# Token tiles of one batch (112 rows) turned into seven flat tiles of 128 tokens, with other orders in the last attention steps

**Profiler page.** One profiled execution on the slowest core, in us unless ns is written; L12 is line 12 of the kernel. 1 busy time (PEld: TensorE's weight loads), 2 busy tenths in 40 slices (PEclk: granted clock), 3 DMA queues, 4 the chain that ended last, 5 costly groups with the idle time before them and its releaser, 6 DMA issues.

```text
span 768.4 us, 12409 instructions
## 1 busy us (share of the span) xinstructions
PE 747.4 (97%) x4631; PEld 628.8 (82%) x4631; DVE 496.2 (65%) x788; ACT 381.8 (50%) x960; POOL 497.1 (65%) x408
## 2 busy tenths in 40 slices
PE   5999999999999999999999999999999999999998
PEld 4879887777778766778889898898898898898986
DVE  3678666768777789758736646548348357366463
ACT  4633677778787789556233424334134233334220
POOL 2764358788888767619397956947857668659500
PEclk9999999999999999999999999999999999999999
DMA  9821011011010111170012122031111111111102
GB/s 284 303 75 42 1 42 42 2 42 43 2 43 1 57 56 56 39 220 4 1 55 59 52 88 77 1 110 56 52 59 55 55 55 56 55 60 50 55 1 96
DMA packets 21531, 48.09 MB, mean 63 GB/s; under 512 B 2032, under 2 KB 3568, under 8 KB 20960
## 3 DMA queue, kind: packets, MB, share of 16 engines
q1 hardware_dynamic: 21472, 47.31, 18.4%
HBM read 43.61 MB, written 1.84 MB: 59 GB/s over the span
## 4 chain that ended last, share of the span: by engine, by line
PE 80%; DVE 10%; ACT 3%; SPq 2%; issue 2%; DMA 2%; DVEq 0%; ACTq 0%
PE ps L307 24%; PE ps L309 22%; PE ps L308 22%; PE ps L629 4%; PE ps L612 3%; PE ps L645 2%; DVE tmp L1590 2%; DMA wv_raw<-in_wvT 2%; DVE blk L1595 2%; ACT prob L981 1%; SPq L362 1%; DVE h_lo L1223 1%; DVE u L1590 1%; SPq L361 1%; DVE nmax L1407 0%
## 5 line engine op out<-in xcount | busy, mean ns | idle before, releaser
L1813 POOL TENSOR_TENSOR prob<-prob,prec 112x1028 f32<-112x1028 f32 x64 | 91.4, 1450 | 33.3 <-DVE prec L1412 32.5
L1915 POOL TENSOR_TENSOR w_res<-w_raw,w_hi 128x512 fp32r<-128x512 f32 x56 | 90.7, 1631 | 32.1 <-ACT w_hi L842 31.5
L981 ACT ACTIVATE prob<-ps,nmax 112x257 f32<-112x257 f32 (+1 forms) x256 | 103.3, 431 | 14.7 <-DVE nmax L1407 14.4
L307 PE MATMUL ps<-ed_hi,h_hi 128*128 128x512 f32 x224 | 88.0, 393 | 1.1 <-DVE h_lo L1223 0.9
L1606 DVE SCALAR_TENSOR_TENSOR acc<-ps,wtok,acc 128x512 f32<-128x512 f32 x56 | 41.7, 748 | 72.8 <-PE ps L309 72.7
L308 PE MATMUL ps<-ed_lo,h_hi 128*128 128x512 f32 x224 | 87.2, 390 | 0.0
L309 PE MATMUL ps<-ed_hi,h_lo 128*128 128x512 f32 x224 | 87.2, 389 | 0.0
L308 PE MATMUL ps<-t_lo,w_hi 128*128 128x448 f32 x224 | 82.0, 366 | 0.0
L307 PE MATMUL ps<-t_hi,w_hi 128*128 128x448 f32 x224 | 81.9, 365 | 0.0
L1824 POOL TENSOR_TENSOR ed_lo<-ed_raw,ed_hi 128x512 fp32r<-128x512 f32 x32 | 40.8, 1306 | 53.4 <-ACT ed_hi L842 53.4
L1173 ACT ACTIVATE blk<-blk 128x896 f32<-128x896 f32 x28 | 26.7, 954 | 90.7 <-DVE blk L1590 90.7
(11 more groups left out here) (286 smaller groups left out, 2044.8 us busy)
## 6 DMA issues: line engine op xcount, KB each, us to landing
ed_raw<-in_wd SPq DMA_DIRECT2D x8, 1024.0 KB, 5.4
w_raw<-in_wg SPq DMA_DIRECT2D x7, 1024.0 KB, 5.5
w_raw<-in_wu SPq DMA_DIRECT2D x7, 1024.0 KB, 5.5
ctx_raw<-in_ctxT SPq DMA_DIRECT2D x8, 768.0 KB, 4.6
txt_raw<-in_ctx_txt SPq DMA_DIRECT2D x2, 944.0 KB, 6.8
X<-in_x SPq DMA_DIRECT2D x1, 1792.0 KB, 14.6
out<-acc SPq DMA_DIRECT2D x7, 256.0 KB, 2.0
wk_raw<-in_wkT SPq DMA_DIRECT2D x2, 512.0 KB, 5.4
```

What stands on the lines that cost most here:

```text
L307: pe.matmul(o, wh, xh, start=first, stop=False)
L981: act.activation(prob[g][:, r, k0:k1], ps[0:S, r, k0:k1], ACT.Exp, bias=nmax[:, g, r, kind:kind + 1], accum_out=psums[:, g, r, kind:kind + ...
L1813: pool.tensor_tensor(p, p, prec[:, g, :, kind:kind + 1].to_broadcast([S, R, k1 - k0]), ALU.mult)\
L1915: pool.tensor_tensor(results[u][i], sources[u][i], f(w_hi[u][i][:]), ALU.subtract).then_inc(w_lo_done[u], 1)
```

**Old kernel.**

- device time, median of 3 (lowest to highest): 770.77 us (770.46 to 771.46)
- profiled execution: its time / its span: 770.44 us / 768.4 us
- TensorE busy: 747.4 us, 97% of the span
- GpSimd / VectorE / ScalarE busy: 497.1 / 496.2 / 381.8 us
- granted TensorE clock: full in all 40 slices of the span
- chain of work that ended last: PE 80%, DVE 10%, ACT 3%, rest below 3% each

**Computes.**

```python
x = x + attn(_layernorm(x), Wq, Wkv, Wo, bo)              # S = 112, window 64 and global 64: every pair is masked
x = x + xattn(_layernorm(x), ctx_2048, ...)               # 16 heads of 32
x = x + ffn(_layernorm(x), Wg, Wu, Wd, Wr, temperature)   # 8 experts, all computed
return x

def xattn(x, context, ...):
    q = rms_norm(linear(x, q_w, q_b), norm_q_w)
    k = rms_norm(linear(ctx_txt, k_w, k_b), norm_k_w); v = linear(ctx_txt, v_w, v_b)            # 118 rows
    k_img = rms_norm(linear(ctx_img, k_img_w, k_img_b), norm_k_img_w); v_img = linear(ctx_img, v_img_w, v_img_b)  # 257 rows
    return linear(attention(q, k, v) + attention(q, k_img, v_img), o_w, o_b)

def ffn(x, Wg, Wu, Wd, Wr, temperature):
    weights = golden_weights(sigmoid(x @ Wr / temperature))     # tokens x 8
    h = silu(einsum('btd,edf->betf', x, Wg)) * einsum('btd,edf->betf', x, Wu)
    return einsum('bte,betd->btd', weights, einsum('betf,efd->betd', h, Wd))
```

**Patch.** X, its statistics, `xn1`, `xn2`, `ot` and the rows of the output projection are held as seven tiles of 128 flat tokens instead of eight of 112. The selecting matrices of the first attention are made for tokens that cross from one batch to the next within a tile. The transposed rows of the first norm are copied out in eight pieces, since the two halves of 448 tokens cut tile 3. Tile j of the projection waits for the last batch that it touches. In `STEPS` the next to last step has no projection any more, and the two last ones hold one transpose each. From step 26 on the third transpose of the probabilities comes ahead of `t2`. On ScalarE the normalising of `xn2` is ahead of the weight splits, the copy of a step's first keys is behind the first head's exponentials, and VectorE makes the sums for the second half's experts in another order. The sums of squares of the second half of q are multiplied a step sooner.

The diff, without the allocations and slices that only go from `S` and `B` to `P` and `NT`:

```diff
-QSTEP = 9
-BIAS_STEPS = (2, 6, 10, 11, 14, 15, 18, 19)
+QSTEP = 8
+BIAS_STEPS = (2, 6, 10, 11, 14, 15, 18)
...
 STEPS += [((u, B - 1), (v, B - 1)) for u, v in (("k0", "k1"), ("k2", "k3"), ("v0", "s"), ("v1", "v2"))]
-STEPS += [(None, ("o", 0)), (None, ("o", 1))] + [(("t2", b - 2), ("o", b)) for b in range(2, 7)] + [(("t2", 5), None)]
+STEPS += [(None, ("o", 0)), (None, ("o", 1))] + [(("t2", j - 2), ("o", j)) for j in range(2, NT - 1)]
+STEPS += [(("t2", NT - 3), None), (("t2", NT - 2), None)]
...
     UNITS += [u for u in units if u]
-UNITS += [("pv", N - 1), ("t2", 6), ("o", 7), ("lg", 0), ("t2", 7), ("lg", 1), ("tl",)]
+UNITS += [("pv", N - 1), ("o", NT - 1), ("lg", 0), ("t2", NT - 1), ("lg", 1), ("tl",)]
 AT = {u: i for i, u in enumerate(UNITS)}
+PIECES = [(0, 0, P, 0), (1, 0, P, P), (2, 0, P, 2 * P), (3, 0, HALF - 3 * P, 3 * P)]
+PIECES += [(3, HALF - 3 * P, P, 0)] + [(j, 0, P, j * P - HALF) for j in range(4, NT)]
+def last_batch(j):
+    return (P * j + P - 1) // S
...
         A6 = A5 + 14336
-        X = at("X", A6, [S, B, D])
+        X = at("X", A6, [P, NT, D])
...
             sp.dma_start(txt_raw[1][:], ctx_txt[1]).then_inc(d_txt[1], 16)
-            sp.dma_start(X[:], x.rearrange("b q d -> q b d")).then_inc(d_x, 16)
+            sp.dma_start(X[:], x.rearrange("(t p) d -> p t d", p=P)).then_inc(d_x, 16)
...
             sp.wait_ge(fill_mm, AT["pv", N - 1] + 1)
-            flat = 0
-            while flat < NTOK:
-                b, s = divmod(flat, S)
-                t, p = divmod(flat, P)
-                n = min(S - s, P - p)
-                if s == 0:
-                    until_read(sp, ("o", b))
-                sp.dma_start(acc[p:p + n, t, :], X[s:s + n, b, :]).then_inc(d_acc, 16)
-                flat += n
-            sp.wait_ge(d_acc, 16 * n_acc)
-            sp.wait_ge(xn2_done, B)
+            for j in range(NT):
+                until_read(sp, ("o", j))
+                sp.dma_start(acc[:, j, :], X[:, j, :]).then_inc(d_acc, 16)
+            sp.wait_ge(d_acc, 16 * NT)
+            sp.wait_ge(xn2_done, NT)
...
-            def broadcast(b):
-                if b >= 4:
-                    pe.wait_ge(x1_done, b - 3)
-                pe.matmul(ps[0:S, b % 4, :], sel[:, b, :], o4_hi[:, :], start=True, stop=False)
-                pe.matmul(ps[0:S, b % 4, :], sel[:, b, :], o4_lo[:, :], start=False, stop=True).then_inc(broadcast_mm, 1)
+            def broadcast(j):
+                if j >= 4:
+                    pe.wait_ge(x1_done, j - 3)
+                rows = sel[:].rearrange("p b s -> p (b s)")[:, j * P:(j + 1) * P]
+                pe.matmul(ps[:, j % 4, :], rows, o4_hi[:, :], start=True, stop=False)
+                pe.matmul(ps[:, j % 4, :], rows, o4_lo[:, :], start=False, stop=True).then_inc(broadcast_mm, 1)
...
-            for b in range(B):
-                rows = slice(HD * (b % 4), HD * (b % 4) + HD)
-                pe.matmul(ps[rows, 0, :], rmask[:, b, :], X[:, b, :], start=(b < 4), stop=(b >= 4))
-            for b in range(B):
-                rows = slice(HD * (b % 4), HD * (b % 4) + HD)
-                mm = pe.matmul(ps[rows, 1, 0:1], rmask[:, b, :], mv[:, b, 0:1], start=(b < 4), stop=(b >= 4))
+            for j in range(NT):
+                rows = slice(HD * (j % 4), HD * (j % 4) + HD)
+                pe.matmul(ps[rows, 0, :], rmask[:, j, :], X[:, j, :], start=(j < 4), stop=(j + 4 >= NT))
+            for j in range(NT):
+                rows = slice(HD * (j % 4), HD * (j % 4) + HD)
+                mm = pe.matmul(ps[rows, 1, 0:1], rmask[:, j, :], mv[:, j, 0:1], start=(j < 4), stop=(j + 4 >= NT))
...
-            def transpose_x1(b):
-                pe.wait_ge(xn1_done, b + 1)
-                if b < 4:
-                    pe.wait_ge(x1_done, B)
+            def transpose_x1(j):
+                pe.wait_ge(xn1_done, j + 1)
+                if j < 4:
+                    pe.wait_ge(x1_done, NT)
                 else:
-                    pe.wait_ge(xt1_lo_done, b - 3)
+                    pe.wait_ge(xt1_lo_done, j - 3)
                 for c in range(C):
-                    mm = pe.transpose(ps[:, b % 4, c * S:(c + 1) * S], xn1[b % 2][:, c * P:(c + 1) * P], ident[0:S, 0:S])
+                    mm = pe.transpose(ps[:, j % 4, c * P:(c + 1) * P], xn1[j % 2][:, c * P:(c + 1) * P], ident[:, :])
...
                 queries(0, c)
-                transpose_x1(4 + c)
+                if 4 + c < NT:
+                    transpose_x1(4 + c)
...
                 pe.wait_ge(wr_lo_done, 1)
-                for b in range(4 * h, 4 * h + 4):
-                    until_read(pe, ("t2", b))
+                for j in range(4 * h, min(4 * h + 4, NT)):
+                    until_read(pe, ("t2", j))
...
                     first_product(0, 0, 0, False)
-                dense(STEPS[n][0])
-                turn(n, 2)
+                if n >= 4 * (B - 2) + 2:
+                    turn(n, 2)
+                    dense(STEPS[n][0])
+                else:
+                    dense(STEPS[n][0])
+                    turn(n, 2)
...
             first_product(0, 0, 0, True)
-            turn_x2(6)
             first_product(0, 0, 1, True)
-            project_out(7)
+            project_out(NT - 1)
...
             first_product(0, 0, 2, False)
-            turn_x2(7)
+            turn_x2(NT - 1)
...
             def split_o(b):
-                until_read(act, ("pv", 4 * b + 3))
+                until_read(act, ("pv", 4 * last_batch(b) + 3))
...
                     act.wait_ge(fill_mm, AT["o", b - 2] + 1)
-                hi(ot_hi[b % 2][:, :, :], QF[:, :, b * S:(b + 1) * S]).then_inc(ot_hi_done, 1)
+                hi(ot_hi[b % 2][:, :, :], QF[:, :, b * P:(b + 1) * P]).then_inc(ot_hi_done, 1)
...
                     key_root(b + 1)
-                if n == QSTEP + 1:
+                if n == QSTEP + 2:
                     query_root(1)
-                if m >= 0 and m < 6:
+                if 0 <= m < NT - 2:
                     split_o(m + 1)
+                if m == NT - 1:
+                    x2_root(m - 1)
...
                     xt_out(m - 2)
+                if m == NT - 1:
+                    x2_norm(m - 1)
                 first = STEPS[n][0] if m < 2 else None
-                if first and first[0][0] == "k":
-                    dense_out(first)
-                    first = None
...
                     split_e(0, 1, 2, C)
-                if m >= 1:
+                if 1 <= m < NT - 1:
...
                 dense_out(STEPS[n][1])
+                if 1 <= m < NT - 1:
+                    x2_norm(m - 1)
...
                     split_e(0, 1, 0, 2)
-                if m >= 1:
-                    x2_norm(m - 1)
...
-            split_o(7)
-            xt_out(6)
-            x2_root(7)
-            x2_norm(7)
+            split_o(NT - 1)
+            x2_root(NT - 1)
+            x2_norm(NT - 1)
...
             logits_out(0)
-            xt_out(7)
+            xt_out(NT - 1)
...
                 key_norm(0, c)
-            for b in range(4, B):
-                xt1_rest(b)
+            for i in range(4, len(PIECES)):
+                xt1_rest(i)
...
-            def t_parts(b):
-                u, s = ("t2", b), slice((b - 4) * S, (b - 3) * S)
-                p = in4(ps[:, bank(u), 0:C * S])
-                dve.wait_ge(xt_hi_done, b + 1)
+            parted = {}
+            def second_half(j):
+                t0 = max(HALF, j * P)
+                return slice(t0 - HALF, j * P + P - HALF), slice(t0, j * P + P)
+            def t_parts(j):
+                u = ("t2", j)
+                s, t = second_half(j)
+                p = in4(ps[:, bank(u), :])[:, :, t.start - j * P:P]
+                dve.wait_ge(xt_hi_done, j + 1)
                 dve.tensor_tensor(t_raw[0][:, :, s], p[:, 0:2, :], xh[0][:, :, s], ALU.subtract).then_inc(dve_own, 1)
-                first = own.next()
-                dve.tensor_tensor(t_raw[3][:, :, s], p[:, 2:4, :], f(xt_hi[:, 0:2, b * S:(b + 1) * S]), ALU.subtract)\
-                   .then_inc(dve_own, 1)
-                xt_rest(b)
-                until_read(dve, ("t2", b - 4))
-                dve.wait_ge(dve_own, first)
+                own.next()
+                dve.tensor_tensor(t_raw[3][:, :, s], p[:, 2:4, :], f(xt_hi[:, 0:2, t]), ALU.subtract).then_inc(dve_own, 1)
+                parted[j] = own.next()
+                xt_rest(j)
+            def t_rests(j):
+                s, t = second_half(j)
+                until_read(dve, ("t2", j - 3))
+                until_read(dve, ("t2", j))
+                dve.wait_ge(dve_own, parted[j])
+                dve.tensor_tensor(t_raw[3][:, :, s], t_raw[3][:, :, s], f(xt_lo[:, 0:2, t]), ALU.subtract).then_inc(t_sum[3], 1)
                 dve.tensor_tensor(t_raw[0][:, :, s], t_raw[0][:, :, s], xl[0][:, :, s], ALU.subtract).then_inc(t_sum[0], 1)
-                until_read(dve, u)
-                dve.wait_ge(dve_own, own.next())
```

(156 more changed lines are left out.)

**Predicted.** TensorE was taken to bound the kernel, busy 747.4 of 768.4 us. Less TensorE work (-4.1), saved waits (-2.0) and larger ScalarE copies (+0.4) gave -5.7 us: 770.8 becomes 765.1 us, range 762.0 to 768.4.

**After the run.** Run time went down by 0.73%.

| | before | after |
|---|---|---|
| device time, median (lowest to highest) | 770.62 us (770.19 to 771.46) | 764.89 us (764.58 to 765.62) |
| ratio, 95% interval | | 0.9927, 0.9914 to 0.9940 |
| profiled execution: time / span | 770.44 / 768.4 us | 765.62 / 764.2 us |
| TensorE busy | 747.4 us | 740.3 us |
| GpSimd / VectorE / ScalarE busy | 497.1 / 496.2 / 381.8 us | 495.8 / 494.9 / 382.1 us |

The two spans are 4.2 us apart and the medians 5.7. Of the difference, 0.9 us comes from which executions were profiled (after, 765.62 us against a median of 764.89; before, 770.44 against 770.62). The other 0.6 us stands outside the spans: the device time is 2.0 to 2.1 us more than the span in the kernels with tiles of 112, and 1.4 to 1.5 us more in those with flat tiles. What makes this 0.6 us is open.

A forecast was written before the change was run, and what follows sets the result against it.

The forecast's parts named there:

- spreading and batch sums of one tile: Before the attention steps: two spreading matmuls go, 0.5 us; two of 16 batch-sum matmuls go, 0.8 us together.
- one projection less, waits for `xn` gone after it: Step 30's projection goes, 2.85 us of TensorE work; 2.0 us of waits ahead of the transposes of `xn` go too.
- Work that leaves a full engine leaves the time: On TensorE, one projection, a spreading product and two batch-sum matmuls go; mostly the time goes too, 4.1 us.
- 2.0 of the 4.0 us of waits for `xn` would be won: TensorE's transposes of `xn` waited 4.0 us for ScalarE, 1.41 after the last step; 2.0 us counted as saved.
- The key copy and the sums of q count for nothing, as TensorE is nearly full: In attention steps, the later copy of the keys and earlier sums of q were counted as nothing.
- The strongest way to the other side: Delayed key copy holds a PSUM bank, 0.4 us in 14 steps; ScalarE-filled steps grow 0.5; 773 us. Slower by over 0.2%: 0.05.
- The late steps would lose 0.4 us from larger copies, and the new order would only move waits: Four ScalarE-filled late steps: two copies each of 512 columns for 448, 0.4 us lost; remaining `xn` waits only moved.

The follow-up runs named there:

- two other variants of the changed kernel: Changed kernel with transposes of `xn` ahead of the third transpose of the probabilities again, 764.73 us; changed kernel with normalising of `xn` behind the weight splits again, 765.08 us.

**Why the total came out as forecast and the parts did not.**

**The main cause.** The kernel went from 770.6 to 764.9 us for two reasons. The larger is that one of eight tiles is gone, and with it work and waits on TensorE. By the traces this won 1.0 us of the 1.2 ahead of the attention steps, and 4.9 us in the last two steps and the work behind them; no run took the tile alone away. The smaller, which the prediction had at nothing, is that a step's first copy of keys on ScalarE now stands behind the first head's exponentials. With this copy put back alone the kernel took 767.65 us, while two other variants of the changed kernel on the same chip took 764.7 and 765.1, and steps 1 to 22 took 2.48 us more in the trace. With the copy's new place alone in the old kernel, these steps took 2.57 us less. The new orders in the last steps worked against this with 1.5 us, and the experts' part gave 2.2 us of the lead back. That the sum still met the forecast is partly luck: 2.5 us won in the early steps and 0.6 us outside the profiled span, for which the prediction had no term, stood against 1.8 us more lost in the late steps and 2.2 us lost in the experts.

| part | forecast | by the traces |
|---|---|---|
| spreading and batch sums of one tile | -1.3 | -1.2 |
| place of the key copy, earlier sums of q | 0 | -2.5 |
| late steps with a projection and a transpose of `xn` | +0.4 | +2.2 |
| one projection less, waits for `xn` gone after it | -4.8 | -4.9 |
| experts | 0 | +2.2 |
| outside the profiled span | 0 | -0.6 |
| sum | -5.7 | -4.8 (profiled executions), -5.7 (medians) |

**Work that leaves a full engine leaves the time: right in kind, somewhat too high in size.** The prediction took 4.1 us for one projection and the two small products, at the distance of two matmul starts (2.85 us for twelve). From the batch sums to step 1 it took 1.0 us less for 1.3 forecast: the spreading won the 0.5 us it should, from 6.26 to 5.77 us between its first and last matmul, and the batch sums about 0.4 for 0.8. Step 30, which lost the projection, shrank from 10.14 to 7.99 us, 2.15 for 2.85. There the product with the values now waits 0.5 us more, and VectorE had ops of 1.22 us that take 0.16 elsewhere.

**2.0 of the 4.0 us of waits for `xn` would be won: too low.** Behind step 30 the lead grew from 3.61 us to 6.36. The transpose behind the last step and its 1.41 us of wait are gone, as is the wait of 0.57 us in step 31, and the wait of the product with the values after it went from 0.76 to 0.33 us.

**The key copy and the sums of q count for nothing, as TensorE is nearly full: wrong for the copy.** This was the failed step. TensorE was busy for nearly all of those steps, but the busy time held a wait: the scores stretched from 0.90 to 1.31 us because their PSUM was still read by exponentials that stood behind a copy, and the copy behind the keys. With the copy put back alone the steps of 7.25 us took 7.64 to 7.69 again, and all score matmuls together were busy for 33.6 us, as before, for 30.5. This came in seven steps; two others took a part back, so that 2.5 us stayed up to step 23 and 2.2 up to step 30. For the sums of q it was right: they moved 0.75 us from step 9 to step 8, and the two steps took 14.65 us before and 14.64 us with the earlier sums and the copy's old place.

**The strongest way to the other side was that the copy keeps a PSUM bank and TensorE waits 0.4 us a step: the sign was wrong.** No such wait came. Seven steps got shorter by about that amount (7.66 to 7.25 us in one of them).

**The late steps would lose 0.4 us from larger copies, and the new order would only move waits: mis-sized by 1.8 us.** Steps 27 and 28 went from 6.50 us to 7.20 and 7.08. The prediction had read that ScalarE was full there (6.47 of 6.50 us), but not asked what the new order does to a round that goes through three engines. With the third transpose of the probabilities first, TensorE waits for `pt`, then makes the transposes of `xn`, and ScalarE and VectorE wait for those: ScalarE was busy for only 6.81 of 7.08 us. With both orders undone the steps took 6.70 and 6.66 us, with TensorE's order alone undone 6.83 and 6.84, with ScalarE's alone undone 7.14 and 6.92, and the kernel with both undone was 1.5 us faster than the changed one on the same chip (763.78 against 765.29 us). The rest, 0.16 to 0.20 us a step, stayed with both undone: it belongs to the larger tiles and VectorE's other order, which no run parts.

**The experts had no term, as if they stayed the same: wrong by 2.2 us.** The changed kernel's lead of 6.4 us at the first logits was 4.5 us after the fifth expert's down projection. At that place TensorE waited 1.62 us for `h_lo` instead of 0.15. VectorE before it, in the changed kernel and in the kernel before:

```profile
574.76 1.85 DVE L1624 TENSOR_TENSOR blk<-blk,tmp 128x896 f32<-128x896 f32 x1
577.09 1.09 DVE L1619 TENSOR_TENSOR tmp<-u,ps 128x896 f32<-128x896 f32 x1 [0.48 <-DVE blk L1624]
578.21 2.22 DVE L1624 TENSOR_TENSOR blk<-blk,tmp 128x896 f32<-128x896 f32 x1
```

```profile
580.69 1.86 DVE L1595 TENSOR_TENSOR blk<-blk,tmp 128x896 f32<-128x896 f32 x1
582.68 1.09 DVE L1590 TENSOR_TENSOR tmp<-u,ps 128x896 f32<-128x896 f32 x1
583.81 1.09 DVE L1595 TENSOR_TENSOR blk<-blk,tmp 128x896 f32<-128x896 f32 x1
```

GpSimd at the same time, in the changed kernel and in the kernel before:

```profile
578.19 1.29 POOL L1949 TENSOR_TENSOR w_res<-w_raw,w_hi 128x512 fp32r<-128x512 f32 x1 [2.54 <-ACT w_hi L852]
```

```profile
584.14 1.92 POOL L1915 TENSOR_TENSOR w_res<-w_raw,w_hi 128x512 fp32r<-128x512 f32 x1 [2.54 <-ACT w_hi L842]
```

VectorE stood idle for 0.48 us ahead of one addition, where the kernel before has 0.13 us, and so came 0.35 us late. Its next product (578.21) started 0.02 us behind GpSimd's op (578.19), not 0.33 us ahead of it, and took 2.22 us instead of 1.09, while GpSimd's took 1.29 instead of 1.92. The Trainium skill (SBUF — State Buffer, "Who interferes with whom") says that a VectorE instruction with two SBUF inputs contends with a GpSimd instruction that reads SBUF, and that issue order decides who blocks. The trace agrees: whoever started second grew by nearly what the other had left. VectorE's product grew by 1.13 us where GpSimd had 1.27 left, and in the kernel before GpSimd's op grew by 0.63 us where VectorE had 0.76 left. The 0.35 us more of VectorE's gap and the 1.13 us of the longer op make the 1.5 us. With both new orders undone a second tie of this kind came at the fourth expert: VectorE's product started 0.05 us behind a GpSimd op (519.08 and 519.03), took 2.19 us, and TensorE waited 0.49. Why VectorE came late at the fifth expert, with flat tiles only, stays open.

Another 0.4 us were lost at one place, the first product of the second expert. In the program it waits for VectorE's last `hf`. In the changed kernel and in the kernel before:

```profile
371.18 0.62 DVE L1572 TENSOR_TENSOR hf<-silu,ps 128x448 f32<-128x448 f32 x1
371.94 0.44 PE L318 MATMUL ps<-xt_hi,w_hi 128*128 128x448 f32 x1
```

```profile
377.07 0.62 DVE L1543 TENSOR_TENSOR hf<-silu,ps 128x448 f32<-128x448 f32 x1
378.07 0.36 PE L307 MATMUL ps<-xt_hi,w_hi 128*128 128x448 f32 x1
```

VectorE's `hf` led the kernel before by only 5.89 us, TensorE by 6.43 at the down projection ahead of it. The `hf` ended at 371.80 and the product started 0.14 us behind it and 0.53 us behind the last matmul of the down projection (371.41), for 0.22 us before. The last 0.3 us of the lead was lost behind the last matmul, where the lead was still 4.5 us; the reason is open.

**What to carry over.**

In a chain of engines that reuse a PSUM buffer, an instruction put ahead of the one that frees the buffer can cost time even where the consumer looks fully busy: compare the length of the same group of matmuls in different steps (0.90 and 1.31 us here) before counting a reorder as nothing. Where a step is a round through several engines, an order on one of them is judged by who waits for its second item, not by the wait that it removes; try each order on its own. Forecasts that agree in the sum can hold errors of 2 us in several parts, so check them at landmarks.

**What was not expected of the hardware.**

The same VectorE product of 896 columns took 1.09 us when it started 0.33 us ahead of a GpSimd op and 2.22 us when it started 0.02 us behind it, and the late start (a gap of 0.48 us for 0.13) that made it lose that race came at the same expert in all six traces of kernels with flat tiles. Eight score matmuls took 0.90 or 1.31 us with no idle time shown between them, though the program has a wait for ScalarE in their middle.
